# A decoder layer on one core: last attention batch and routing interleaved with the shared feed-forward, in two SBUF arenas

## The chip, the core and the metric

One core of one Trainium2 chip runs the whole program. The metric is the device time of one execution in microseconds. The kernel before takes 2518.64 us (median of 3 runs, 2513.01 to 2520.37).

## The reference

x is (8, 512, 512) in fp32. The layer is three residual blocks, each on a layer norm of x:

```python
x = x + attn(layernorm(x))    # causal, 16 heads; left = latent @ head_mats, scores = left @ latent.T (rank 64), values 32 wide per head
x = x + xattn(layernorm(x))   # 16 heads over 77 context rows
x = x + ffn(layernorm(x))
# ffn: shared = (silu(x @ sw1) * (x @ sw3)) @ sw2                        (hidden width 1024)
#      s = sigmoid(x @ router_w.T); the 2 best of 8 experts by s + bias; gates = s of the two / their sum
#      routed = sum over the two of gate * (gelu(x @ ew1[e]) @ ew2[e])    (hidden width 512)
```

## The kernel before

Every large product is made in three fp16 matmuls (high x high, high x low, low x high), so each fp32 value is held as a high and a low half: ScalarE writes the high half, VectorE (or GpSimd) the low one. All waits are written out as semaphores; each engine runs its own list in order. There are four stages, each ended by a barrier of all engines.

**Attention** (`build_attention`). It runs in turns. A turn has 64 steps, k = 0 to 63: 16 heads of 4 query tiles of batch b. In a step TensorE makes the scores of tile k (`score_tile`), VectorE their maximum (`max_tile`), ScalarE two exponentials (`exp_tile`, fp32 and fp16), GpSimd the low half (`split_probs`), SyncE issues a DMA that transposes both halves, and TensorE multiplies tile k - 6 with the values (`values_tile`, `LAG` = 6). There are 3 score banks, so scores of k wait for the exponentials of k - 2. Between these stand *jobs*, placed by the tables `REST_STEPS` (output projection, cross-attention, third layer norm and router logits of the batch before, b - 1) and `AHEAD_STEPS` (transposes, latent and values of the batch after). A job's halves are made one step later on ScalarE and VectorE. The `left` jobs, one for each head, go to the emptiest of four steps ahead of that head. `XN2_STEP`, `XN3_STEP` are the steps at which ScalarE normalises for the second and third layer norm (four instructions, behind a chain from job `o` or `xo` through VectorE and GpSimd).

Turn 0 has heads and `ahead` only; turns 1 to 6 have everything; turn 7 has heads and `rest`; turn 8 has `rest` alone: the jobs of the last batch, with no head work between them.

**Routing** (first block of `build_ffn`). ScalarE takes the sigmoid of the logits, VectorE runs a chain of dependent small operations that picks the experts and gives each token a slot, TensorE makes two prefix matmuls in it, and SyncE, ScalarE, GpSimd and VectorE load and split the shared weights.

**Shared feed-forward** (second block). Eight groups of 512 tokens; in each TensorE makes 192 matmuls of 512 columns for the hidden layer (`bank[f % 2]`, `bank[2 + f % 2]`) and 96 for the output, 2304 in all. Meanwhile GpSimd loads and splits 13 of the 16 expert matrices, and scatters the slot table.

**Routed experts** (`build_routed`). 72 tiles of 128 rows are gathered, multiplied by their expert's two matrices, and added to the output by indirect DMA.

## Time and profile before

| | us |
|---|---|
| median of 3 runs | 2518.64 (2513.01 to 2520.37) |
| profiled execution, its own time | 2513.82 |
| its span | 2512.0 |
| TensorE busy | 2065.9 (82%) |
| VectorE, ScalarE, GpSimd busy | 1200.7, 1039.3, 961.7 |
| mean granted TensorE clock | 0.918 |

Busy time is the time in which an engine had an instruction in flight. Matmuls overlap each other, so the distance from one start to the next is the price of one, and not its duration. The granted clock is a share of 2.4 GHz: 1.00 is that, 0.50 is 1.2 GHz. The profiled execution is 4.8 us under the median.

### The profile page before, as it was taken

What the parts mean: (1) busy time and instruction counts of PE and PEld (TensorE: products, weight loads), DVE (VectorE), ACT (ScalarE), POOL (GpSimd) and SP (SyncE); (2) the same over time, 40 slices, a digit from 0 to 9 for tenths busy, and PEclk for the clock granted to TensorE, in tenths of its full rate; (3) what the DMA queues carried; (4) which work ended last, traced back from release to release, by engine and by line L of the source; (5) the groups of instructions that cost most, each with busy time, mean ns of one, the idle gap of its engine ahead of it and who ended that gap; (6) DMA issues with size and microseconds to landing.
All of it is one profiled execution on the core that took longest, in us unless ns stands there. A gap on an engine that the chain in (4) does not pass through costs nothing. (4 is left out here: it accounts for less than half of the span.)

```text
span 2512.0 us, 47811 instructions
## 1 busy us (share of the span) xinstructions
PE 2065.9 (82%) x15882; PEld 1161.3 (46%) x15883; DVE 1200.7 (48%) x2462; ACT 1039.3 (41%) x2024; POOL 961.7 (38%) x964
## 2 busy tenths in 40 slices
PE   4578878868878788778776753999999989999997
PEld 2344544544544445545444441444444445555553
DVE  4446756656656567567565444223222233333332
ACT  3655655656655556556565222211111122222221
POOL 3754343343343352343343105755500114444442
PEclk9778989989989889899898876999999989999999
DMA  5462453463453543633536018234311124455453
GB/s 185 77 120 56 73 142 53 72 140 62 96 111 63 120 91 63 149 59 72 129 69 137 2 59 149 52 119 131 103 50 50 50 96 83 86 85 90 84 88 60
DMA packets 425583, 224.43 MB, mean 89 GB/s; under 512 B 373688, under 2 KB 373688, under 8 KB 423328
## 3 DMA queue, kind: packets, MB, share of 16 engines
q1 hardware_dynamic: 385440, 128.16, 25.7%
q0 software_dynamic: 21712, 51.46, 10.3%
q10 hardware_dynamic: 18224, 42.16, 5.1%
q8 instruction: 116, 1.90, 0.3%
q14 instruction: 91, 0.75, 0.1%
HBM read 84.98 MB, written 52.83 MB: 55 GB/s over the span
## 5 line engine op out<-in xcount | busy, mean ns | idle before, releaser
L453 POOL TENSOR_TENSOR probs<-probs 128x128 f16<-128x128 f32 (+3 forms) x512 | 403.6, 791 | 711.2 <-ACT probs L553 711.0
L551 ACT ACTIVATE probs<-score_bank,neg_max 128x128 f32<-128x128 f32 (+3 forms) x512 | 269.6, 527 | 203.4 <-DVE neg_max L725 181.9
L725 DVE TENSOR_REDUCE neg_max<-score_bank 128x1 f32<-128x128 f32 (+3 forms) x512 | 242.8, 479 | 80.7 <-PE score_bank L895 77.7
L553 ACT ACTIVATE probs<-score_bank,neg_max 128x128 f16<-128x128 f32 (+3 forms) x512 | 270.7, 529 | 0.0
L1327 PE MATMUL ffn_bank<-experts,w 128*128 128x512 f16 x512 | 194.9, 381 | 34.3 <-PEq L1052 34.3
L1571 PE MATMUL ffn_bank<-experts,w 128*128 x576 | 219.5, 381 | 4.2 <-DVE w L1510 2.6
L1572 PE MATMUL ffn_bank<-experts,w 128*128 x576 | 219.5, 381 | 0.0
L1573 PE MATMUL ffn_bank<-experts,w 128*128 x576 | 219.5, 381 | 0.0
L893 PE MATMUL score_bank<-latents,left 128*128 128x128 f16 (+3 forms) x512 | 165.1, 323 | 59.8 <-DVE left L283 45.2
L907 PE MATMUL y_bank<-values_of,probsT 128*128 128x33 f16 x1280 | 156.3, 184 | 70.3 <-DMA probsT<-probs 61.2
L1448 POOL DMA_INDIRECT out<-w,rows x72 | 113.5, 1577 | 246.1 <-DVE w L1526 207.4
L1262 ACT ACTIVATE gate<-ffn_bank 128x512 f32<-128x512 f32 x64 | 38.2, 597 | 384.9 <-PE ffn_bank L1329 376.0
L1328 PE MATMUL ffn_bank<-experts,w 128*128 128x512 f16 x512 | 194.8, 380 | 0.0
L1329 PE MATMUL ffn_bank<-experts,w 128*128 128x512 f16 x512 | 194.7, 380 | 0.0
L907 PEld LDWEIGHTS y_bank<-values_of,probsT 128*128 128x128 f16 x1280 | 119.1, 100 | 123.5 <-DMA probsT<-probs 73.6
L1478 ACT ACTIVATE w<-ffn_bank 128x512 f16<-128x512 f32 x72 | 43.0, 597 | 316.0 <-PE ffn_bank L1561 316.0
L894 PE MATMUL score_bank<-latents,left 128*128 128x128 f16 (+3 forms) x512 | 168.7, 329 | 0.0
L1291 DVE SCALAR_TENSOR_TENSOR gate<-ffn_bank,gate 128x512 f32<-128x512 f32 x64 | 44.3, 692 | 256.9 <-PE ffn_bank L1329 256.9
L909 PE MATMUL y_bank<-values_of,probsT 128*128 128x33 f16 x1280 | 151.9, 180 | 5.7 <-issue 5.7
L908 PE MATMUL y_bank<-values_of,probsT 128*128 128x32 f16 x1280 | 151.7, 180 | 0.0
L1517 DVE TENSOR_TENSOR w<-ffn_bank,w 128x512 f16<-128x512 f32 x72 | 49.8, 692 | 200.4 <-ACT w L1478 200.4
L283 DVE SCALAR_TENSOR_TENSOR left<-job_bank,left 64x512 f16<-64x512 f32 x128 | 88.9, 694 | 86.2 <-ACT left L493 83.0
(276 smaller groups left out, 5205.4 us busy)
## 6 DMA issues: line engine op xcount, KB each, us to landing
experts<-in_ew POOLq DMA_DIRECT2D x13, 1024.0 KB, 5.9
probsT<-probs SPq DMA_TRANSPOSE x512, 2.8
x_res<-in_x ACTq DMA_DIRECT2D x8, 1024.0 KB, 9.6
x<-x_res ACTq DMA_DIRECT2D x8, 1024.0 KB, 4.4
xn<-xn ACTq DMA_DIRECT2D x8, 1024.0 KB, 5.1
xn_transposed<-xT ACTq DMA_DIRECT2D x8, 1024.0 KB, 5.4
experts<-xn_transposed SPq DMA_DIRECT2D x8, 1024.0 KB, 4.9
experts<-x SPq DMA_DIRECT2D x8, 1024.0 KB, 5.7
```

Source lines behind the costliest of these rows:

```text
L453: nc.gpsimd.tensor_tensor(low_of(probs16, j), probs_of(j), high_of(probs16, j), ALU.subtract).then_inc(probs_low, 1)
L551: nc.scalar.activation(probs_of(k).rearrange("p n t -> p (n t)"), src, ACT.Exp, bias=bias, scale=1.0).then_inc(exp_done, 1)
L553: nc.scalar.activation(high_of(probs16, k).rearrange("p n t -> p (n t)"), src, ACT.Exp, bias=bias, scale=1.0).then_inc(exp_done, 1)
L725: nc.vector.tensor_reduce(neg_max[:, k % STEPS:k % STEPS + 1], score_bank[k % BANKS][:, 0:n], AX_X, ALU.max, negate=True).then_inc(max_don ...
L894: nc.tensor.matmul(out[:, 0:n], lhs, t.latent[:, 1, 0:n], start=False, stop=False)
L907: nc.tensor.matmul(out, ph, values[:, 0, u, h % H, :], start=(u == 0), stop=False)
L1327: nc.tensor.matmul(out_bank, w[:, 0, c, fs], xt(0, c), start=(c == 0), stop=False)
L1328: nc.tensor.matmul(out_bank, w[:, 0, c, fs], xt(1, c), start=False, stop=False)
L1329: last = nc.tensor.matmul(out_bank, w[:, 1, c, fs], xt(0, c), start=False, stop=(c == KT - 1))
L1571: nc.tensor.matmul(bank_[:], lhs[:, 0, c], w(0, c), start=(c == 0), stop=False)
L1572: nc.tensor.matmul(bank_[:], lhs[:, 0, c], w(1, c), start=False, stop=False)
L1573: last = nc.tensor.matmul(bank_[:], lhs[:, 1, c], w(0, c), start=False, stop=(c == KT - 1))
```

## The change

1. All SBUF buffers are views into two arenas, `dead` (buffers that are dead once the last heads are done) and `field` (the 16 expert slots, of which several hold attention buffers before). PSUM is one list of 8 banks. So shared feed-forward, routing and attention can be in one block, with no barrier between them.
2. The shared feed-forward is cut into 192 *units* of 12 matmuls (8 groups of 16 hidden and 8 output units). TensorE runs unit k behind the jobs of step k of turn 8, and the other 128 units after that turn. Hidden units of `w1` share one bank, those of `w3` have two, the outputs two.
3. The six 1 MB pieces of the shared weights are loaded, split and written back to DRAM (`sw_split`), one in each of turns 1 to 6: load at step 25 and store at step 48 on SyncE's queue, high half on ScalarE at step 46, low half on VectorE at 47. Four of the split pieces are read back at step 12 of turn 7 by ScalarE's queue, two in turn 8 by SyncE's.
4. The routing chain goes on VectorE a few operations at a time, behind units 64 and on; GpSimd then scatters the slot table. The 16 expert matrices are split by ScalarE and VectorE in quarters, one quarter behind each of units 68 to 131, no longer by GpSimd; four go through DRAM (`late_split`).
5. `REST_STEPS`, `AHEAD_STEPS` and the steps of the layer norms are new for all turns.

```diff
+DEAD = {"x_in": 0, "x1T": 8192, "wv": 16384, "values0": 24576, "probs16": 33024, "probs": 43264, "left": 48384, "probsT": 50432,
+        "values1": 60672, "latents": 69120, "head_mat": 73216, "w_basis": 77312}
+SHARED = {"w1": 0, "w3": 16384, "w2": 33024, "gT": 50432, "gate": 69120}
...
+FIELD = {"x_res": 0, "xn": 1, "xT": 2, "yT": 3, "qT": 4, "c_probsT": 5, "xwq": 6, "xwk": 7, "xwv": 8, "xwo": 9, "wo": 14, "y": 15}
+FIELD_SMALL_AT = 10 * SLOT
+RAW_SLOTS = (12, 13)
+GROUP_XT_SLOT, X2_SLOT = 14, 15
...
-    "ctxT": (2,),
-    "k": (4,),
-    "cv": (6,),
-    "yT": (8, 8, 9, 9),
-    "o": (11, 11, 12, 12),
-    "x2T": (16, 17, 17, 18),
-    "q": (20, 21, 22, 23),
-    "cs": (23, 23, 24, 25, 26, 27, 29, 30, 33, 33, 35, 35, 39, 39, 40, 41),
-    "cpT": (27, 28, 29, 30, 32, 32, 34, 35, 38, 38, 40, 42, 44, 44, 45, 46),
-    "cy": (29, 32, 34, 37, 40, 43, 46, 49),
-    "y2T": (51, 52, 52, 52),
-    "xo": (54, 54, 55, 55),
+    "ctxT": (0,),
+    "k": (2,),
+    "cv": (3,),
+    "yT": (6, 6, 7, 8),
+    "o": (10, 10, 11, 12),
+    "x2T": (15, 15, 16, 16),
+    "q": (20, 20, 21, 22),
+    "cs": (23, 23, 24, 25, 26, 26, 29, 30, 31, 31, 35, 36, 39, 39, 40, 41),
+    "cpT": (28, 28, 30, 30, 32, 32, 34, 38, 38, 38, 42, 42, 43, 44, 45, 46),
+    "cy": (29, 32, 36, 39, 42, 43, 46, 49),
+    "y2T": (51, 51, 52, 52),
+    "xo": (55, 56, 56, 57),
     "x3T": (60, 60, 61, 61),
     "logits": (63,)}
 
 AHEAD_STEPS = {
-    "x1T": (13, 14, 15, 19),
-    "latent": (24,),
-    "v": (28, 36, 42, 48),
-    "left": (61,)}
+    "x1T": (19, 19, 21, 21),
+    "latent": (22,),
+    "v": (28, 37, 44, 49),
+    "left": (60,)}
...
+PIECE_LOAD_STEP, PIECE_STEP, PIECE_STORE_STEP = 25, 46, 48
+WEIGHTS_STEP, FIRST_XT_STEP = 12, 56
+GROUP_UNITS = 24
+UNITS = B * GROUP_UNITS
+EXPERT_UNIT, POSITIONS_UNIT = 68, 72
+LATE = (12, 13, 14, 15)
+EXPERT_ORDER = (6, 7, 8, 9, 10, 11, 0, 1, 2, 3, 12, 13, 14, 15, 4, 5)
...
-K_LOW_STEP, XN2_STEP, XN3_STEP = 6, 14, 57
-CONTEXT_STEP, LOADS_STEP, X2_STORE_STEP, XN_STORE_STEP = 25, 1, 57, 60
-RES_BIAS_STEPS, X1_BIAS_STEPS, NORMALISE_STEPS = (6, 7, 8, 9), (19, 20, 21, 22), (10, 11, 11, 12)
-LN2_SCALE_STEP, LN3_SCALE_STEP, LN1_SCALE_STEP = 13, 56, 10
+K_LOW_STEP, XN2_STEP, XN3_STEP = 4, 14, 59
+CONTEXT_STEP, LOADS_STEP, X2_STORE_STEP, XN_STORE_STEP = 32, 1, 59, 60
+RES_BIAS_STEPS, X1_BIAS_STEPS, NORMALISE_STEPS = (4, 6, 8, 9), (18, 20, 21, 22), (9, 10, 12, 13)
+LN2_SCALE_STEP, LN3_SCALE_STEP, LN1_SCALE_STEP = 13, 57, 9
...
+                def shared_piece(t, j):
+
+                    if j == PIECE_LOAD_STEP:
+                        sp.wait_ge(job_ready, t.done(("q", NG - 1)))
+                        sp.dma_start(piece_raw, piece_of(ffn.sw, t.b)).then_inc(piece_loaded, 16)
+                    if j == PIECE_STORE_STEP:
+                        sp.wait_ge(piece_low, t.b)
+                        sp.dma_start(piece_of(ffn.sw_dram, t.b), piece_split.rearrange("p h n -> p (h n)")).then_inc(piece_stored, 16)
...
+                        sp.wait_ge(y_ready, B * H * TT)
+                        sp.wait_ge(piece_stored, 7 * 16)
+                        ffn.sp_start(sp)
+                        sp.wait_ge(job_ready, t.done(("yT", KT - 1)))
+                        sp.wait_ge(x2_stored, B * 16)
+                        ffn.sp_load_x2(sp, 0)
+                        sp.wait_ge(job_ready, t.done(("o", TT - 1)))
+                        sp.wait_ge(xT_stored, B * 16)
+                        ffn.sp_load_xT(sp, 1)
+                        for u in range(H * TT):
+                            ffn.sp_unit(sp, u)
+                        for s in (x2_stored, xn_stored, xT_stored):
+                            sp.wait_ge(s, (B + 1) * 16)
+                        sp.wait_ge(job_done, t.jobs + len(t.order))
+                        for u in range(H * TT, UNITS):
+                            ffn.sp_unit(sp, u)
+                        ffn.sp_end(sp)
...
+                        act.wait_ge(job_ready, t.jobs)
+                        act.wait_ge(y_ready, t.b * (H * TT))
+                        act.wait_ge(piece_stored, 5 * 16)
+                        ffn.load_hidden_weights(act)
...
+                        if k == WEIGHTS_STEP:
+                            load_shared(t)
+                        if t.heads and not t.ahead and k == FIRST_XT_STEP:
+                            act.wait_ge(job_ready, t.done(("cy", 2 * TT - 1)))
+                            ffn.load_first_xT(act)
+                        if t.rest and t.ahead and k == PIECE_STEP:
+                            act.wait_ge(piece_loaded, b * 16)
+                            act.wait_ge(job_ready, t.done(("cs", TT * NG - 1)))
+                            nc.scalar.activation(piece_split[:, 0], piece_raw, ACT.Copy, scale=WSCALE).then_inc(piece_high, 1)
...
+                        if not t.heads and 1 <= k <= H * TT:
+                            ffn.act_unit(act, k - 1)
...
+                ffn.act_sigmoid(act, job_done, jobs_in_all)
+                for u in range(H * TT, UNITS):
+                    ffn.act_unit(act, u)
+                    ffn.act_expert(act, u)
...
+                    if t.rest and t.ahead and k == PIECE_STEP + 1:
+                        wait_apart(dve, piece_high, t.b, dve_waits)
+                        low(piece_split[:, 1], piece_raw, WSCALE, piece_split[:, 0]).then_inc(piece_low, 1)
...
+                routing = ffn.dve_routing(dve)
+                for u in range(H * TT, UNITS):
+                    ffn.dve_unit(dve, u)
+                    ffn.dve_expert(dve, u)
+                    next(routing, None)
...
+                        if not t.heads:
+                            if k == 0:
+                                pe.wait_ge(exp_done, B * H * TT * 2)
+                            if k == 2 * FT:
+                                pe.wait_ge(y_normed, B * H)
+                            ffn.pe_unit(pe, k)
...
+                for u in range(H * TT, UNITS):
+                    ffn.pe_unit(pe, u)
+                    if u == POSITIONS_UNIT:
+                        ffn.pe_positions(pe)
...
-POOL_PIECES = (0, 1, 2)
...
-                    for n in range(4):
-                        piece_high(act, n)
...
-                        pool.dma_start(raw_tile, matrix(m).rearrange("(a p) c -> p a c", p=P)).then_inc(mat_loaded, 16)
-                        pool.wait_ge(mat_loaded, 16 * n + 16)
-                        nc.gpsimd.tensor_scalar(raw_tile, raw_tile, WSCALE, 0.0, ALU.mult, ALU.add).then_inc(mat_step, 1)
-                        pool.wait_ge(mat_step, 2 * n + 1)
-                        nc.gpsimd.tensor_copy(experts[:, m, 0], raw_tile).then_inc(mat_step, 1)
-                        pool.wait_ge(mat_step, 2 * n + 2)
-                        nc.gpsimd.tensor_tensor(experts[:, m, 1], raw_tile, experts[:, m, 0], ALU.subtract).then_inc(mat_done, 1)
...
+            if w == 0:
+                wait(pe, self.silu_done, n)
+                bank, weights = self.hidden_bank[0][0], self.w1
+            else:
+                wait(pe, self.g_done, n - 1)
+                bank, weights = self.hidden_bank[1][n % 2], self.w3
+            x, fs = self.group_xT[g], slice(f * P, f * P + P)
+            for c in range(KT):
+                nc.tensor.matmul(bank[:], weights[:, 0, c, fs], x[:, 0, c], start=(c == 0), stop=False)
+                nc.tensor.matmul(bank[:], weights[:, 0, c, fs], x[:, 1, c], start=False, stop=False)
+                last = nc.tensor.matmul(bank[:], weights[:, 1, c, fs], x[:, 0, c], start=False, stop=(c == KT - 1))
```

TensorE's order at the third layer norm of the last batch. Before, the output projection `xo` ends (L781 to L783), 16 transposes of the normalised rows follow, then the router's products:

```order
L781 MATMUL job_bank<-xwo,yT 128x512
L782 MATMUL job_bank<-xwo,yT 128x512
L783 MATMUL job_bank<-xwo,yT 128x512
L799 MATMUL job_bank<-ident,xn 128x128 x16
L781 MATMUL job_bank<-router,xT 128x8
L782 MATMUL job_bank<-router,xT 128x8
L783 MATMUL job_bank<-router,xT 128x8
```

After, all buffers are called `field`, `dead` and `bank`. L1463 to L1465 are matmuls of a hidden unit, L946 are the transposes of two of the four jobs:

```order
L1463 MATMUL bank<-field,dead 128x512
L1464 MATMUL bank<-field,dead 128x512
L1465 MATMUL bank<-field,dead 128x512
L946 MATMUL bank<-field 128x128 x8
L1463 MATMUL bank<-field,dead 128x512
L1464 MATMUL bank<-field,dead 128x512
L1465 MATMUL bank<-field,dead 128x512
```

The 16 transposes stand in two pairs of jobs with a unit of 12 matmuls between and behind them, where nothing stood between before.

ScalarE's order in the middle of the last batch's turn. Before: q with its bias (L522), exponentials of the cross-attention (L544) and copies of transposed probabilities (L493):

```order
L531 ACTIVATE xn<-x_res,shift,rstd 128x512 x4
L493 ACTIVATE xT<-job_bank 128x512 x4
L522 ACTIVATE qT<-job_bank,q_bias 128x512 x4
L544 ACTIVATE c_probs<-c_probs 128x1232
L493 ACTIVATE c_probsT<-job_bank 77x512 x4
L544 ACTIVATE c_probs<-c_probs 128x1232
L493 ACTIVATE c_probsT<-job_bank 77x512 x4
L544 ACTIVATE c_probs<-c_probs 128x1232
```

After: L633 is q, L657 the cross-attention's exponential, L600 the copies, L1286 the silu and L1281 the high half of a unit:

```order
L633 ACTIVATE field<-bank,field 128x512 x4
L1286 ACTIVATE dead<-bank 128x512
L657 ACT_TABLE_LOAD
L657 ACTIVATE field<-field 128x1232
L1286 ACT_TABLE_LOAD
L1286 ACTIVATE dead<-bank 128x512
L1281 ACTIVATE dead<-dead 128x512
L600 ACTIVATE field<-bank 77x512 x2
L1286 ACTIVATE dead<-bank 128x512
L1281 ACTIVATE dead<-dead 128x512
```

Silu and exponential alternate, and each change of function has an ACT_TABLE_LOAD: 8 of them around the four exponentials of this turn, 1 ahead of the first silu, and 2 around the sigmoid of the routing.

ScalarE's order at the third layer norm of turn 7, where heads still run. Before: L531 normalises, L493 is the high half of the last head's `left`, L551 and L553 are the exponentials of a step:

```order
L551 ACTIVATE probs<-score_bank,neg_max 128x128
L553 ACTIVATE probs<-score_bank,neg_max 128x128
L591 DMA x<-x_res 128x4x512
L531 ACTIVATE xn<-x_res,shift,rstd 128x512 x4
L493 ACTIVATE left<-job_bank 128x512
L551 ACTIVATE probs<-score_bank,neg_max 128x256
L553 ACTIVATE probs<-score_bank,neg_max 128x256
L551 ACTIVATE probs<-score_bank,neg_max 128x384
L553 ACTIVATE probs<-score_bank,neg_max 128x384
```

After: L600 is `left`'s high half, L644 normalises, L664 and L666 are the exponentials:

```order
L664 ACTIVATE dead<-bank,field 128x256
L666 ACTIVATE dead<-bank,field 128x256
L600 ACTIVATE dead<-bank 128x512
L664 ACTIVATE dead<-bank,field 128x384
L666 ACTIVATE dead<-bank,field 128x384
L721 DMA x<-field 128x4x512
L644 ACTIVATE field<-field 128x512 x4
L664 ACTIVATE dead<-bank,field 128x512
L666 ACTIVATE dead<-bank,field 128x512
L726 DMA xn<-field 128x4x512
```

The high half of `left` has moved ahead of the normalising, which it stood behind.

## Rows read from the trace of the kernel before

**Rows 1.** Busy time by stage: stretch, its length, engines' busy us (instructions), PEclk, DMA share, GB/s

```profile
869.20:1043.20 174.00, 136.63 (x1409) 86.17 (x1409) 111.93 (x253) 101.98 (x208) 66.95 (x82) 0.91 0.47 94
...
1371.60:1499.40 127.80, 83.92 (x680) 53.57 (x676) 58.16 (x125) 35.95 (x57) 14.39 (x14) 0.78 0.14 42
1499.40:1548.70 49.30, 0.61 (x2) 0.13 (x2) 27.04 (x62) 9.34 (x6) 21.77 (x13) 0.50 1.18 208
1548.70:2047.00 498.30, 498.23 (x2302) 225.49 (x2303) 125.74 (x162) 80.92 (x133) 181.08 (x118) 1.00 0.24 78
2047.00:2058.40 11.40, 2.70 (x12) 1.69 (x10) 4.78 (x6) 3.04 (x3) 4.13 (x4) 0.64 0.32 115
```

**Rows 2.** TensorE in order of time, last turn and routing; [idle before <- releaser]

```profile
1381.04 0.21 PE L907 MATMUL y_bank<-values_of,probsT 128*128 128x33 f16 x1 [4.04 <-DMA probsT<-probs]
1492.77 3.65 PE L799 MATMUL job_bank<-ident,xn 128*128 128x128 f32 x16 [7.18 <-ACT xn L531]
1548.78 0.59 PE L1327 MATMUL ffn_bank<-experts,w 128*128 128x512 f16 x1 [34.33 <-PEq L1052]
```

**Rows 3.** TensorE in order of time: neighbours, whose starts give a price at full clock

```profile
1429.10 0.29 PE L782 MATMUL job_bank<-k_diag,qT 128*128 128x308 f16 x1
1429.23 0.29 PE L783 MATMUL job_bank<-k_diag,qT 128*128 128x308 f16 x1
...
1480.03 0.38 PE L783 MATMUL job_bank<-xwo,yT 128*128 128x512 f16 x1
1480.24 0.38 PE L781 MATMUL job_bank<-xwo,yT 128*128 128x512 f16 x1
...
1498.00 0.17 PE L781 MATMUL job_bank<-router,xT 128*128 128x8 f16 x1
1498.03 0.17 PE L782 MATMUL job_bank<-router,xT 128*128 128x8 f16 x1
```

**Rows 4.** The chain that ended last, routed stage: start, us, what

```profile
2076.73 0.44 PE ffn_bank L1561 x4
```

**Rows 5.** ScalarE and VectorE in order of time: exponential, table load, sigmoid, routing's ends, 128x2048 splits

```profile
1433.03 1.23 ACT L544 ACTIVATE c_probs<-c_probs 128x1232 f32<-128x1232 f32 x1 [4.95 <-DVE c_probs L683]
...
1502.20 1.28 ACT L1055 ACT_TABLE_LOAD   x1 [5.16 <-PEq L389]
...
1503.50 0.42 ACT L1055 ACTIVATE experts<-logits 128x256 f32<-128x256 f32 x1
...
1505.96 0.43 DVE L1123 TENSOR_TENSOR experts<-experts,bias_row 128x256 f32<-128x256 f32 x1 [6.39 <-DMA bias_row<-in_r_bias]
...
1531.73 0.20 DVE L1180 CAST tile_expert<-ef 128x72 int32<-128x72 f32 x1
...
2053.14 1.91 ACT L1464 ACTIVATE experts<-w 128x2048 f16<-128x2048 f32 x1 [10.78 <-PEq L1203]
...
2055.08 2.29 DVE L1503 SCALAR_TENSOR_TENSOR experts<-w,experts 128x2048 f16<-128x2048 f32 x1 [6.62 <-ACT experts L1464]
```

**Rows 6.** ScalarE and VectorE groups of the shared stage, the costliest groups of the page

```profile
L1262 ACT ACTIVATE gate<-ffn_bank 128x512 f32<-128x512 f32 x64 | 38.2, 597 | 384.9 <-PE ffn_bank L1329 376.0
L1291 DVE SCALAR_TENSOR_TENSOR gate<-ffn_bank,gate 128x512 f32<-128x512 f32 x64 | 44.3, 692 | 256.9 <-PE ffn_bank L1329 256.9
```

**Rows 7.** TensorE in order of time, two stalls of a steady turn

```profile
919.22 0.66 PE L799 MATMUL job_bank<-ident,xn 128*128 128x128 f32 x4 [2.64 <-ACT xn L531]
...
1034.45 0.28 PE L893 MATMUL score_bank<-latents,left 128*128 128x128 f16 x1 [5.94 <-DVE left L283]
```

**Rows 8.** Waits for the transposing DMA at a start of a turn (690 to 720), us, times, longest

```profile
PE y_bank L907 <- DMA probsT<-probs: 8.0, 5, 3.8
```

**Rows 9.** The same in the first turn (0 to 150)

```profile
PE y_bank L907 <- DMA probsT<-probs: 17.1, 7, 5.3
```

**Rows 10.** DMA issues: KB each, median us from issue to landing

```profile
x<-x_res ACTq DMA_DIRECT2D x8, 1024.0 KB, 4.4
...
experts<-in_sw SPq DMA_DIRECT2D x6, 1024.0 KB, 15.1
```

More of the change, by code:

```diff
@@ L25 @@
 XSCALE = float(HD) ** -0.5 / (WSCALE * WSCALE)
-NE = 8
+NE, TOPK = 8, 2
+F = 1024
+FT = F // P
+N = B * T
+TILES = N // P
+SLOT_TILES = -(-(TOPK * N // P + NE - 1) // 2) * 2
+NM = 2 * NE
 STEPS = 2 * TT
@@ L224, in build_attention @@
         latents = sb("latents", [P, 2, 2, T], F16)
-        values_of = sb("values_of", [P, 2, 2, TT, H, VW], F16)
+        values_of = [sb(f"values{parity}", [P, 2, TT, H, VW], F16) for parity in range(2)]
         left = sb("left", [P, 2, T], F16)
@@ L413, in body @@
                             transpose_probs(t, j)
+                            if t.rest and t.ahead:
+                                shared_piece(t, j)
+                    else:
[16 more added lines that the diff above has]
+                        ffn.sp_end(sp)
                 turns(sp, body)
@@ L513, in job @@
                     elif name == "x3T":
+                        if i == 0 and t.ahead:
+                            act.wait_ge(piece_low, t.b)
                         ins = copy_high(xT[:, 0, i], src[:])
@@ L567, in load_context, with load_shared @@
                     act.dma_start(ctx_sb[:], of_batch(ctx_in, t.b, "s c")).then_inc(ctx_loaded, 16)
+                def load_shared(t):
+                    if t.heads and not t.ahead:
+                        act.wait_ge(job_ready, t.jobs)
+                        act.wait_ge(y_ready, t.b * (H * TT))
+                        act.wait_ge(piece_stored, 5 * 16)
+                        ffn.load_hidden_weights(act)
                 def body(t):
@@ L764, in body @@
                         between(t, k)
+                        if not t.heads and 1 <= k <= H * TT:
+                            ffn.dve_unit(dve, k - 1)
                 for tile in range(TT):
@@ L1594, in _ @@
                 x_transposes(0, 1)
-                pe.wait_ge(x_slot_low, 1)
+                for s in late_loaded:
+                    pe.wait_ge(s, 16)
                 def ordered(i, k):
@@ L1643 @@
     columns = lambda v: v.reshape(NG, P).T
+    pieces = lambda w: w.reshape(2, w.shape[0] // (2 * P), P, w.shape[1]).transpose(0, 2, 1, 3).reshape(2, P, -1)
     arrays = {
```

793 lines of the change are left out of this document (414 added, 379 removed).

## The prediction

> **What bounds the kernel now.** I read the stretches by stage first, then TensorE's own list in order of time, then the other engines where TensorE waits. In the stretches [rows 1] the reader is to look at TensorE's busy time against the length, and at the granted clock. From 1548.7 to 2047.0 (shared feed-forward) TensorE is busy for 498.23 of 498.30 us at clock 1.00: 2304 matmuls at 216 ns, which nothing but fewer matmuls can shorten. The stage ahead of it is the opposite. The last batch's turn (1371.6 to 1499.4) takes 127.8 us with TensorE busy for 83.9 at a mean clock of 0.78, and the routing (1499.4 to 1548.7) takes 49.3 us with TensorE busy for 0.6. Its list shows why [rows 2]: it waits 4.04 us for a transposing DMA, 7.18 us for the third layer norm's chain, and 34.33 us for the barrier at the end of the routing. A steady attention turn (174.0 us, clock 0.91) is mixed: TensorE is busy for 136.6 us and waits in small pieces. The change puts work that needs only TensorE's time (64 units) into the gaps of the last turn, and the routing behind units, so the terms are: what the two poor stages cost beyond their matmuls, what goes back into attention for it, and the seam to the routed stage.
>
> **The merged stretch.** Before, from 1371.6 to 2047.0: 675.4 us. After, if TensorE never waits, it is the 498.3 us of the 2304 matmuls plus the jobs of turn 8 at full clock. Their prices are distances between starts [rows 3]: 216 ns for 512 columns, 130 ns for 308, 27 ns for the smallest; four fp32 transposes take 0.44 us [rows 4]. Counted in the code: o, q, xo 48 each and cv 13 of 512 columns, 157 x 0.216 = 33.9; cs 48 x 0.130 = 6.2; 132 transposes (ctx 4, four layer transposes of 16, cpT 64), 33 x 0.44 = 14.5; and 339 small ones (k 48, cy 192, logits 48, remaining values 51) x 0.027 = 9.2. The sum is 63.8 us. The small ones have 77 columns at most, so their bound above is twice the price (+9). That gives 498.3 + 63.8 = 562.1 us, **113.3 us less**, if the clock is 1.00.
>
> What stays as a wait in it. The chains of turn 8 lie under units. A unit is 12 x 0.216 = 2.6 us. Between the last `xo` (step 57) and the first third-norm transpose (step 60) stand three units, 7.8 us, against a chain of 7.18 [rows 2]; the second norm has steps 12 to 15, the same. The wait for the DMA has units of its own ahead of it. TensorE starts unit 0 after the last exponential of the heads: about 1 us.
>
> ScalarE is the engine that can be late. The hidden units of `w1` share one bank, so the silu must be done before the next `w1` unit two steps on: one unit and two steps' jobs, some 4 us. Around each of the four exponentials ScalarE has a table load of 1.28, the exponential of 1.23, a second load of 1.28 [rows 5], and the silu of 0.60 [rows 6], 4.4 us, and a copy or two of 0.6 between. I charge 1.5 us each, 6 in all; 0 to 12. In the trace the sigmoid starts 1.30 us behind the start of its table load, so that the load is the whole price there [rows 5]. The Trainium skill ("ScalarE: Activation LUTs", What ACT_TABLE_LOAD costs) puts a switch at 2.66 us, with a drain of 1.38 beside the 1.283 of the load, and tells authors to batch calls by table set, which this order does not do. By it the eight switches in the turn would be 11 us dearer, and the merged stretch up to that much longer. By that one row the trace does not agree, though ScalarE was idle ahead of it.
>
> VectorE carries the routing. Its chain runs from 1505.96 to 1531.93, 26 us [rows 5], now over some 20 units (64 to 83), which take 52 us. There it also has 4 output additions, 6 x 2 operations of a group's hidden part and 16 quarters of experts: 28 operations of 0.69 [rows 6] or less, 17 us. 43 of 52 is filled, but in the hidden part of the group 12 units (31 us) hold some 17 us of chain and 15 of the rest, with one unit of slack. I charge 3 us; 0 to 8. The matrices' quarters cost ScalarE and VectorE 1.91/4 and 2.29/4 [rows 5], under a unit of 2.6, and GpSimd, which was alone with them, is off this path. A matrix of 1 MB has five units, 13 us, to land; the pieces of the same size took 15.1 when several were loaded at once and other 1 MB transfers 4.4 [rows 10]. Hidden; 0 to 4 if it comes late once. Waits in all: 1 + 6 + 3 = **10 us** (1 to 25). Net of this stretch: -103.
>
> **The seam.** The last matmul's addition, the store of 1 MB and the barrier stay. What goes is the last matrix's split between barrier and first product, 1.91 on ScalarE and then 2.29 on VectorE with the low halves queued behind it [rows 5]; of the 11.4 us [rows 1] the first product then comes **2 us** earlier (0 to 4).
>
> **What attention pays.** (a) Each of turns 1 to 6 has one 128x2048 copy on ScalarE and one split on VectorE at steps 46 and 47. Nearest rows: 1.91 and 2.29 [rows 5], 4.2 us in series. Steps there hold little TensorE work, and scores of k wait for the exponentials of k - 2, so a late maximum is felt two steps on. What is queued behind them are the exponentials of step 46 and the maximum of 48, and TensorE's scores of 48 to 50 wait for those. I take half: 2.0 us x 6 = **12** (0 to 25). (b) The same turns move 2 MB more. The load stands in SyncE's queue between transposes 25 and 26. Values are needed six steps after scores, some 16 us (6 x 174.0/64) [rows 1], and 1 MB lands in 4.4 us by the store of the same size [rows 10]; I take 0.5 us a turn, **3** (0 to 20). (c) Step 12 of turn 7 reads 4 MB back on ScalarE's queue. The nearest rows are the starts of turns: 8.0 us of waits for transposes with 2 to 3 MB in flight [rows 8], 17.1 with all of the weights' loads in the first turn [rows 9]. I take **8** (0 to 17), nearer to the first since those loads begin together with others. The Trainium skill ("DMA: Bandwidth & Descriptors", Issuing engines are not separate DMA queues) says that transfers from all engines run on the same 16 DMA engines and interleave; that speaks against a free load on ScalarE's queue, and the waits of 8.0 at a turn's start, where the loads are on that queue too, agree.
>
> (d) The new steps change seven turns. Two stalls tell what can move [rows 7]. Before, 5.94 us are spent on head 15's `left`, whose high half stands behind the third normalising on ScalarE. After, it stands ahead of it. But the transposes at step 60 then wait for the chain of 7.18 us [rows 2] with three light steps under it (some 2.5 us), so the wait is late by 4.7: a gain of about 1. At the second norm the `x1T` jobs, which lay between `o` and `x2T`, have moved to steps 19 to 21, and `x2T` is a step earlier: 2.64 us becomes some 4, a loss of about 1.5. I take **0**, and -3 to +3 for each of seven turns, -21 to +21.
>
> **Sum.** Against the profiled execution's own time, 2513.8: 2513.8 - 113.3 + 10 - 2 + 12 + 3 + 8 + 0 = 2431.5. That execution is 4.8 us under the median of the runs shown (spread 7.4). I say **2432 us**, a ratio of 0.966.
>
> **Rivals.**
> *The steps help more than the pieces cost.* Each turn loses 3 us of its stalls (of 8.6 in the two rows [rows 7]), the pieces lie in slack: 2431.5 - 21 - 12 = 2399. For it: a stall also costs clock (0.91 in a turn, 1.00 in the shared stage [rows 1]). Against: the chains that make the stalls are the same. Chance 0.15.
> *The merged stretch is not TensorE's.* ScalarE's switches at the full 12, VectorE's routing at 8, small jobs at twice, matrices late by 4: 2431.5 + (25 - 10) + 9 = 2456. For it: the single bank. Against: waits are bridged by two banks elsewhere. Chance 0.12.
> *A table switch costs twice its load* when ScalarE is busy on both sides: 8 x 1.28 [rows 5] = 10 more on TensorE, 2442. For it: TensorE waits for each silu. Against: the one row. Chance 0.05. (This is the Trainium skill's rule of "ScalarE: Activation LUTs", What ACT_TABLE_LOAD costs.)
> *Attention pays the upper ends of (a) to (c):* 25 + 20 + 17 against 23, +39: 2470. For it: VectorE and ScalarE are in the chain of every step. Against: both are idle for over a third of a steady turn [rows 1]. Chance 0.13.
> *The clock does not rise.* The 64 units among small jobs run at 0.92, as a turn does: (166 + 64)/0.92 - 230 = 20 more, 2452. Chance 0.05.
> *Slower than before.* The load in SyncE's queue holds up transposes 26 and on in each of turns 1 to 6. It decides from (82 + 3)/6 = 14 us a turn: landing in 15.1 us [rows 10] with nothing of it under the lag, and the store likewise, would be 30 x 6 = 180, 2609. Against: 16 us of lag. Chance 0.02.
> *The units don't fill the gaps,* since they stand behind waits themselves (silu for the single bank): then turn 8 keeps its 127.8 - 83.9 = 44 us, and only the routing is saved: 2475. Chance 0.02.
>
> My forecast has 0.46. The range that holds 8 in 10 goes from the first rival's time to just short of the third's, and leaves out the half of each that lies beyond, and the last two: 2398 to 2468. Faster 0.97, within 0.3% (about what a measurement tells from no change) 0.01, slower 0.02.
>
> **What would show it.** After: a stretch of about 572 us from the last logits of turn 7 to the last shared matmul, TensorE over 0.97 busy at clock 1.00 from its first units; waits of TensorE for silu of 1 to 2 us near the four exponentials; a steady turn of 174 + 2.5 us; transposing-DMA waits in turn 7 behind step 12. I am wrong if a steady turn moves by more than 4 us, if the stretch exceeds 590, or if the seam grows.

## The result, and the profile after

| | before | after |
|---|---|---|
| median, us (spread) | 2515.85 (2513.01 to 2520.37) | 2313.08 (2305.25 to 2315.07) |
| profiled execution: time, span | 2513.8, 2512.0 | 2315.07, 2313.3 |
| TensorE's mean granted clock | 0.918 | 0.950 |

The ratio is 0.919 [0.916, 0.921]: 8.1% less time where I had forecast 3.4%. The direction was right, the time lies 85 us below the low end of the range. A second series of the changed kernel gave 0.919 [0.916, 0.921] as well.

The first reading is by stage, as in [rows 1]. The ends of the stages are the starts of the instruction that writes a batch's `logits`, at the end of each turn. Stretch, length, busy time (instructions) of TensorE, its weight loads, VectorE, ScalarE and GpSimd, granted clock, DMA share, GB/s, of the kernel after:

```profile
808.90:976.40 167.50, 133.69 (x1410) 86.88 (x1409) 112.03 (x252) 104.35 (x210) 68.61 (x82) 0.92 0.56 109
976.40:1136.00 159.60, 131.32 (x1411) 84.47 (x1409) 110.90 (x252) 104.31 (x210) 68.07 (x82) 0.94 0.56 115
1282.20:1512.20 230.00, 229.13 (x1439) 118.63 (x1436) 93.10 (x178) 72.58 (x114) 15.25 (x14) 0.99 0.20 64
1282.20:1851.70 569.50, 563.92 (x2987) 269.85 (x2983) 221.53 (x408) 155.02 (x261) 83.96 (x87) 1.00 0.38 101
```

The last shared matmul and the first routed one by line (count: min/median/max ns, first and last start), after:

```profile
L1478 PE MATMUL bank<-dead x256: 377/379/379, 1346.5 to 1851.3; 128*128 128x512 f16 x128
L1690 PE MATMUL bank<-field,dead x576: 379/379/634, 1860.5 to 2298.6; 128*128 x192
```

The last batch's turn with its 64 units (third row) is full: 229.13 of 230.00 us, where the turn alone was busy for 83.92 of 127.80 [rows 1]. The units take 64 x 12 x 0.216 = 166 us, so turn 8 costs 64.0 us beyond them. The whole stretch from the last logits of turn 7 is 569.5 us instead of 675.4 (fourth row).

The first two rows are the surprise. The turn that took 174.0 us [rows 1] takes 167.5, and its successor 159.6 where it took 174.4. Yet these turns received work (a piece of the shared weights each), and my sum gave them 2.5 us more.

The books over the span, cut at the starts of the same instructions (the last shared matmul started at 2047.35 before):

| part | before | after | difference | predicted |
|---|---|---|---|---|
| start to the last logits of turn 7 | 1371.6 | 1282.2 | -89.4 | +23 |
| to the last shared matmul | 675.8 | 569.1 | -106.7 | -103 |
| to the first routed product | 11.1 | 9.2 | -1.9 | -2 |
| to the end | 453.6 | 452.8 | -0.8 | 0 |

So one row is wrong, by 112 us, and it is attention.

### The profile page after: what moved, and what is told of

Read it like the earlier page. It is cut to its first block and busy times, and to the rows that moved or that the text cites. A ratio compares the mean times of both kernels' runs of the same rounds, so it can differ in the third digit from the quotient of the medians.

```text
span 2313.3 us, 47788 instructions
## 1 busy us (share of the span) xinstructions
PE 2005.7 (87%) x15882; PEld 1148.0 (50%) x15883; DVE 1211.5 (52%) x2526; ACT 1083.1 (47%) x2094; POOL 836.5 (36%) x906
## 5 line engine op out<-in xcount | busy, mean ns | idle before, releaser
L558 POOL TENSOR_TENSOR dead<-dead 128x128 f16<-128x128 f32 (+3 forms) x512 | 412.2, 812 | 603.6 <-ACT dead L666 603.6
L664 ACT ACTIVATE dead<-bank,field 128x128 f32<-128x128 f32 (+3 forms) x512 | 270.2, 528 | 174.5 <-DVE field L864 159.3
L666 ACT ACTIVATE dead<-bank,field 128x128 f16<-128x128 f32 (+3 forms) x512 | 271.3, 530 | 0.0
L864 DVE TENSOR_REDUCE field<-bank 128x1 f32<-128x128 f32 (+3 forms) x512 | 241.3, 475 | 44.5 <-PE bank L1042 42.2
L356 DVE SCALAR_TENSOR_TENSOR field<-bank,field 77x512 f16<-77x512 f32 (+2 forms) x272 | 178.8, 679 | 154.4 <-ACT field L600 152.9
L928 PE MATMUL bank<-field 128*128 128x512 f16 (+4 forms) x800 | 224.9, 307 | 31.4 <-DVE field L818 24.5
L929 PE MATMUL bank<-field 128*128 128x512 f16 (+4 forms) x800 | 224.2, 306 | 0.0
L930 PE MATMUL bank<-field 128*128 128x512 f16 (+4 forms) x800 | 224.2, 306 | 0.0
L1690 PE MATMUL bank<-field,dead 128*128 x576 | 219.1, 380 | 2.3 <-DVE dead L1636 1.6
L1691 PE MATMUL bank<-field,dead 128*128 x576 | 219.0, 380 | 0.0
L1692 PE MATMUL bank<-field,dead 128*128 x576 | 218.8, 380 | 0.0
L1463 PE MATMUL bank<-field,dead 128*128 128x512 f16 x512 | 194.7, 380 | 5.3 <-ACT dead L1286 4.7
L600 ACT ACTIVATE field<-bank 77x512 f16<-77x512 f32 (+2 forms) x272 | 154.2, 592 | 94.0 <-PE bank L946 37.7
L1464 PE MATMUL bank<-field,dead 128*128 128x512 f16 x512 | 194.8, 380 | 0.0
L1465 PE MATMUL bank<-field,dead 128*128 128x512 f16 x512 | 194.7, 380 | 0.0
L1601 ACT ACTIVATE dead<-bank 128x512 f16<-128x512 f32 x72 | 43.0, 597 | 316.0 <-PE bank L1680 316.0
L1040 PE MATMUL bank<-dead 128*128 128x128 f16 (+3 forms) x512 | 161.4, 315 | 32.3 <-DVE dead L356 15.6
L600 ACT ACTIVATE dead<-bank 128x512 f16<-128x512 f32 x200 | 118.3, 603 | 138.9 <-PE bank L968 57.8
L946 PE MATMUL bank<-field 128*128 128x128 f32 x512 | 103.0, 361 | 85.2 <-ACT field L644 56.2
```

The costliest lines, as they stand in the source:

```text
L356: return nc.vector.scalar_tensor_tensor(out, in_, scale, high, ALU.mult, ALU.subtract)
L558: nc.gpsimd.tensor_tensor(low_of(probs16, j), probs_of(j), high_of(probs16, j), ALU.subtract).then_inc(probs_low, 1)
L600: return nc.scalar.activation(out, in_, ACT.Copy, scale=scale)
L664: nc.scalar.activation(probs_of(k).rearrange("p n t -> p (n t)"), src, ACT.Exp, bias=bias, scale=1.0).then_inc(exp_done, 1)
L666: nc.scalar.activation(high_of(probs16, k).rearrange("p n t -> p (n t)"), src, ACT.Exp, bias=bias, scale=1.0).then_inc(exp_done, 1)
L864: nc.vector.tensor_reduce(neg_max[:, k % STEPS:k % STEPS + 1], score_bank[k % BANKS][:, 0:n], AX_X, ALU.max, negate=True).then_inc(max_don ...
```

## The experiments

**Where the 112 us come from: the steps alone, and all but the steps.** The kernel before with the new `REST_STEPS`, `AHEAD_STEPS` and the steps of the layer norms, and nothing else of the change:

```diff
 REST_STEPS = {
-    "ctxT": (2,), "k": (4,), "cv": (6,), "yT": (8, 8, 9, 9), "o": (11, 11, 12, 12),
+    "ctxT": (0,), "k": (2,), "cv": (3,), "yT": (6, 6, 7, 8), "o": (10, 10, 11, 12),
...
-K_LOW_STEP, XN2_STEP, XN3_STEP = 6, 14, 57
+K_LOW_STEP, XN2_STEP, XN3_STEP = 4, 14, 59
```

> The kernel before with REST_STEPS, AHEAD_STEPS and all step constants of the changed kernel, and nothing else. Theory 1 (the new steps made attention shorter, by 89 us from the first turn to the last logits of turn 7, pieces included): about 2515 - 90 to 105 = 2410 to 2425, with steady turns of 158 to 165 us. Theory 2 (the arenas, with other addresses and one list of PSUM banks, made it shorter): within 10 of 2515, steady turns of 174 to 177.

Measured: 2402.56 us, ratio 0.958 [0.953, 0.962], 106 us less. The reverse, the changed kernel with the old tables and constants:

> The changed kernel with REST_STEPS, AHEAD_STEPS and the layer-norm step constants of before; arenas, pieces, units and routing as changed. Theory 1 (the steps): steady turns back at 174 to 180 us and 2313 + 90 to 115 = 2403 to 2428. Theory 2 (the arenas): 2303 to 2330.

Measured: 2405.21 us, 0.960 [0.955, 0.964], which is 0.041 of 2513 = 103 us more than the changed kernel. Both ways the new steps are worth over 100 us: what I had entered as 0, -21 to +21. In turns 1 to 6, taken from first exponential to first exponential, a turn fell from 175.6 us on average to 161.0, 14.6 us each; turn 7 fell by 9.4 and turn 0 by 7.7. Turn 8 fell by 5.1 (127.8 to 122.7, from logits to logits).

What a turn gains shows best in who waits for whom. The turn from 1043.2 to 1217.6 of the kernel before, waits of TensorE (line waited at <- engine, tile and line waited for: us in total, times, longest):

```profile
PE y_bank L907 <- DMA probsT<-probs: 6.1, 2, 3.2
PE score_bank L893 <- DVE left L283: 5.9, 1, 5.9
PE job_bank L781 <- DVE c_probs L683: 4.2, 6, 1.2
PE job_bank L781 <- DVE yT L283: 3.2, 1, 3.2
PE job_bank L799 <- ACT xn L531: 2.7, 1, 2.7
PE job_bank L858 <- ACT c_probs L544: 2.4, 2, 1.7
PE job_bank L781 <- DVE qT L678: 1.6, 1, 1.6
PE job_bank L858 <- DVE c_probs L683: 1.4, 2, 1.3
PE job_bank L799 <- DVE yT L283: 1.3, 2, 1.0
PE job_bank L820 <- DVE c_probsT L283: 1.2, 1, 1.2
```

The same turn with the new steps alone (965.1 to 1121.9):

```profile
PE job_bank L799 <- ACT xn L531: 8.0, 2, 4.7
PE job_bank L781 <- DVE c_probs L683: 3.9, 5, 1.2
PE y_bank L907 <- DMA probsT<-probs: 3.3, 1, 3.3
PE job_bank L858 <- DVE c_probs L683: 2.8, 4, 1.0
PE job_bank L799 <- DVE y L740: 2.2, 1, 2.2
PE score_bank L893 <- DVE left L283: 1.8, 1, 1.8
```

The two stalls on which I judged the tables are `left` and `xn`. Together they went from 8.6 to 9.8 us, about what I had said. What is gone are others: the waits for `yT` (3.2 and most of 1.3), for the exponential of the cross-attention (2.4), for `qT` (1.6), for `c_probsT` (1.2), and half of the DMA's. Against that, the wait for `c_probs` from VectorE at L858 doubled (1.4 to 2.8) and one for `y` is new (2.2). The stretches of these two turns add the second part. Before:

```profile
1043.20:1217.60 174.40, 136.77 (x1409) 84.77 (x1409) 110.84 (x253) 101.67 (x208) 66.67 (x82) 0.92 0.43 92
```

With the new steps alone:

```profile
800.40:965.10 164.70, 133.37 (x1409) 86.82 (x1409) 109.55 (x252) 102.67 (x209) 67.27 (x82) 0.91 0.50 99
965.10:1121.90 156.80, 131.22 (x1409) 85.08 (x1409) 108.58 (x251) 102.50 (x209) 66.88 (x82) 0.95 0.53 103
```

The first of them stands against the 174.00 of [rows 1]. In the two turns together TensorE's idle time fell from 75.0 us (348.4 - 273.4) to 56.9, by 18.1, and the busy time of the same 2 x 1409 matmuls from 273.4 to 264.6, by 8.8. Two thirds of the gain are waits. One third is the same work done in less time, with a granted clock of 0.95 instead of 0.92 in the second turn; in the first the clock was 0.91 in both and the busy time still 3.3 less, so not all of that third is the clock.

All six full turns say the same. Their length fell from 1053.6 to 966.1 us: TensorE's idle time from 222.9 to 170.4, by 52.5, and its busy time from 830.7 to 795.7, by 35.0. From the changed kernel with the old tables to the one with the new, it is 53.9 of idle and 22.6 of busy time. How much of the busy part is the clock can be told from the trace's records of the granted clock. TensorE had work in flight at the lower of its two levels (0.50, which is 1.2 GHz) for 166.9 us of these turns before and for 110.1 with the new steps, and for 141.6 and 109.6 us in the other pair. If work at that level lasts twice as long, which is an estimate, this makes 28 of the 35.0 us and 16 of the 22.6. The busy time with that half taken off is 747 us in both kernels with the old steps and 741 in both with the new ones, which speaks for the estimate and leaves 6 us without a cause.

**Which steps.** The tables in four groups of jobs, each with the constants that belong to it, on the kernel before; every other job keeps its old step:

```diff
# early steps
-    "ctxT": (2,), "k": (4,), "cv": (6,), "yT": (8, 8, 9, 9), "o": (11, 11, 12, 12),
+    "ctxT": (0,), "k": (2,), "cv": (3,), "yT": (6, 6, 7, 8), "o": (10, 10, 11, 12),
# first norm, latent, second norm, q
-    "x1T": (13, 14, 15, 19), "latent": (24,), "x2T": (16, 17, 17, 18), "q": (20, 21, 22, 23),
+    "x1T": (19, 19, 21, 21), "latent": (22,), "x2T": (15, 15, 16, 16), "q": (20, 20, 21, 22),
# cross-attention: cs, cpT too
-    "cy": (29, 32, 34, 37, 40, 43, 46, 49), "v": (28, 36, 42, 48),
+    "cy": (29, 32, 36, 39, 42, 43, 46, 49), "v": (28, 37, 44, 49),
-CONTEXT_STEP = 25
+CONTEXT_STEP = 32
# late steps
-    "y2T": (51, 52, 52, 52), "xo": (54, 54, 55, 55), "left": (61,),
+    "y2T": (51, 51, 52, 52), "xo": (55, 56, 56, 57), "left": (60,),
-XN3_STEP = 57
+XN3_STEP = 59
```

> The kernel before with only the new steps of ctxT, k, cv, yT, o (and K_LOW_STEP, RES_BIAS_STEPS). All new steps together gave -106 us (2509 to 2403), 14.6 us in each full turn. Theory A (the turn's start was bound by chains of the last batch's jobs, which now begin two steps earlier; steps 0 to 14 went from 48.0 to 42.4 us): -30 to -45. Theory B (one stall, head 15's left behind the third normalising, 5.94 us): 0 to -10 here.

> The kernel before with only the new steps of x1T, latent, x2T, q (and NORMALISE_STEPS, LN1_SCALE_STEP, X1_BIAS_STEPS). The prediction held that moving x1T out of the gap between o and x2T costs 1.5 us a turn: +10. By the segments of the turn (steps 14 to 26: 32.0 to 30.3 us, and some of 10 to 14) it gains: -10 to -30.

> The kernel before with only the new steps of cs, cpT, cy, v (and CONTEXT_STEP). Steps 26 to 50 went from 58.2 to 52.8 us with little less idle time of TensorE in long waits. If the order of these jobs alone did that: -30 to -40. If it was the same jobs shifted by a step: -10 to 0.

> The kernel before with only the new steps of y2T, xo, x3T, left (and XN3_STEP, LN3_SCALE_STEP, X2_STORE_STEP, XN_STORE_STEP). The prediction's account (left ahead of the normalising, but the chain's wait remains): -7 in all. By the segments (steps 50 to 64: 37.3 to 35.4 us): -10 to -16. Theory B (the one stall is the main gain): -40 or more.

| group | us | ratio | less, us |
|---|---|---|---|
| early | 2481.23 | 0.986 [0.984, 0.989] | 34 |
| first norm to q | 2487.46 | 0.988 [0.986, 0.991] | 28 |
| cross-attention | 2466.99 | 0.981 [0.978, 0.983] | 48 |
| late | 2495.66 | 0.991 [0.988, 0.994] | 19 |

Every group gains, so it is no single stall, and no single table entry. Where in a turn each gains is told by the mean lengths of four stretches in turns 1 to 6, in us (a step starts with its first exponential):

| new steps | steps 0 to 14 | 14 to 26 | 26 to 50 | 50 to 64 |
|---|---|---|---|---|
| none (before) | 48.0 | 32.1 | 58.2 | 37.3 |
| early | **42.6** | 32.2 | 57.6 | 37.5 |
| first norm to q | 46.0 | **30.5** | 57.4 | 37.4 |
| cross-attention | 47.6 | 32.3 | **52.3** | 37.3 |
| late | 46.7 | 31.9 | 57.7 | **35.8** |
| all | 42.4 | 30.4 | 52.8 | 35.4 |

Each group alone takes from its own stretch nearly what all together take there: 5.4, 1.6, 5.9 and 1.5 us a turn, 14.4 where all give 14.6. The four medians add up to 129 us where all together give 106. The excess lies outside the groups' own stretches, 2.7 us a turn in the second group and 2.0 in the late one. Whether it is one gain counted twice or a difference between single executions is not separated.

By the forecast the second group should have cost 10 us, since `x1T` no longer lies under the second norm's chain. That wait did grow (`xn`, from 16.1 to 32.1 us over six turns), and the group still gave 28 us. Two sizes were missed as well: the cross-attention gave 48 where I expected 30 to 40, the late steps 19 where I expected 10 to 16.

The largest gain is from the group that moves jobs by one to three steps inside the cross-attention and touches neither of my two stalls. It also moves the load of the context by seven steps, and that part was not measured alone. Steps 26 to 33, 34 to 41 and 42 to 49 of the turn of [rows 1], in the kernel before:

```profile
951.40:972.30 20.90, 16.65 (x183) 10.61 (x183) 14.80 (x35) 13.19 (x28) 6.32 (x8) 0.92 0.32 63
972.30:996.20 23.90, 19.23 (x234) 12.16 (x235) 17.14 (x42) 14.22 (x28) 6.32 (x8) 1.00 0.35 64
996.20:1009.50 13.30, 11.83 (x191) 8.39 (x188) 10.06 (x25) 10.71 (x24) 5.66 (x7) 1.00 0.45 81
```

and the same steps with the new steps alone:

```profile
881.20:899.80 18.60, 15.15 (x198) 10.62 (x197) 15.10 (x37) 13.34 (x29) 6.29 (x8) 1.00 0.42 85
899.80:917.90 18.10, 15.63 (x209) 9.93 (x205) 14.78 (x37) 13.57 (x27) 6.29 (x9) 1.00 0.46 78
917.90:933.50 15.60, 14.92 (x202) 9.83 (x202) 10.86 (x28) 11.14 (x26) 5.62 (x7) 1.00 0.40 73
```

The first two take 36.7 us instead of 44.8, the third, to which some of the work has moved, 15.6 instead of 13.3: 52.3 instead of 58.1. VectorE has the same 102 instructions in both. They stand more evenly after (37, 37 and 28, before 35, 42 and 25), and it is busy for 42.00 us before and 40.74 after, so its work did not shrink by what the turn gained. TensorE is idle for 6.6 us of them instead of 10.4. My reading, which no run isolates, is that the jobs' place decides how much of VectorE's work TensorE waits for.

**The pieces.** The changed kernel without the pieces' load, splits and store; the shared weights are read from other stored rows of the same size, so the values of the shared part differ:

```diff
-                        if t.rest and t.ahead and k == PIECE_STEP:
...
-                    if t.rest and t.ahead and k == PIECE_STEP + 1:
-                        wait_apart(dve, piece_high, t.b, dve_waits)
-                        low(piece_split[:, 1], piece_raw, WSCALE, piece_split[:, 0]).then_inc(piece_low, 1)
```

> The changed kernel without the load, the two splits and the store of a piece in turns 1 to 6; the shared weights are read from the stored transposed rows in their place (same size and type), so the shared feed-forward computes with other numbers. If the pieces cost what the prediction charged (15 us): 2298. If they lie in slack: 2308 to 2316. If they cost their upper ends (45): 2268.

Measured: 2292.04 us, 0.914 [0.910, 0.918]: 12 us less than the changed kernel by the ratios (0.0047 x 2513), 21 by the medians, 15.6 by the traces' turns 1 to 6 (163.0 against 160.4 us on average). The intervals of the two ratios overlap, so the size is uncertain by some us. I had charged 12 for the splits and 3 for the transfers. By the lengths of the steps the splits' place, steps 42 to 50, gives back 1.3 us a turn and the rest lies mostly at steps 0 to 6 and 56 to 64: about 8 and 8. TensorE's waits for the transposing DMA in turns 1 to 6, with the pieces and without:

```profile
PE bank L1054 <- DMA dead<-dead: 27.0, 16, 4.6
...
PE bank L1039 <- DMA dead<-dead: 17.4, 6, 4.3
```

They are 9.6 us longer (6.0 in the second series' trace), so the second 8 may be the transfers'. No run has one without the other. In idle time of TensorE over those six turns the pieces cost 13.1 us with the new tables (182.6 against 169.4) and 13.5 with the old (236.4 against 222.9 in the kernel before). In the second pair the length differs by 1.1 us only, since the kernel before happened to have more work at the lower clock (166.9 against 141.6 us).

Two variants of the pieces. Later, at steps 55 and 58:

```diff
-PIECE_LOAD_STEP, PIECE_STEP, PIECE_STORE_STEP = 25, 46, 48
+PIECE_LOAD_STEP, PIECE_STEP, PIECE_STORE_STEP = 25, 55, 58
```

> The changed kernel with the piece's splits at steps 55 and 56 and its store at step 58, where TensorE has the xo products and VectorE and ScalarE are busy for half the time, not at 46, 47 and 48. If the 8 us that steps 42 to 50 grew by over six turns are the splits standing alone between light steps: 6 to 10 us less than the changed kernel. Rival, that the splits now delay the third layer norm's chain, for which TensorE waits 3.3 us already: 0 to 12 us more.

Measured: 2304.02 us, 0.916 [0.914, 0.919]; its interval overlaps the changed kernel's, so whether the place matters stays open. And the same splits in quarters, over steps 46 to 49 on ScalarE and 47 to 50 on VectorE, with the store at step 51 instead of 48:

```diff
-                        if t.rest and t.ahead and k == PIECE_STEP:
+                        if t.rest and t.ahead and PIECE_STEP <= k < PIECE_STEP + 4:
...
+                            part = slice((k - PIECE_STEP) * 512, (k - PIECE_STEP) * 512 + 512)
-                            nc.scalar.activation(piece_split[:, 0], piece_raw, ACT.Copy, scale=WSCALE).then_inc(piece_high, 1)
+                            nc.scalar.activation(piece_split[:, 0, part], piece_raw[:, part], ACT.Copy, scale=WSCALE).then_inc(piece_high, 1)
```

> The changed kernel with each piece split in quarters of 512 columns, one at each of steps 46 to 49 on ScalarE and 47 to 50 on VectorE, and the store at 51. If what costs is one long instruction of 1.9 and 2.3 us in front of an exponential and a maximum: 5 to 8 us less than the changed kernel. If it is the work itself: the same within 3.

Measured: 2300.72 us, 0.915 [0.913, 0.918], against 2311.16 and 0.919 [0.916, 0.921] of the changed kernel on the same chip: 10 us less. The two intervals overlap by their edges (0.9163 to 0.9177), so this gain is likely, not certain. The traces agree with it: turns 1 to 6 take 161.1 us on average instead of 163.1, and steps 42 to 50 of them 15.7, where the changed kernel has 16.9 and the one without pieces 15.6. The waits for the transposing DMA also fell, from 23.4 to 17.7 us in those turns, and whether that is the quarters' doing or the later store's isn't separated. It is the lowest time of this study among kernels that compute everything.

**The merged stretch.** The changed kernel with all 192 units behind turn 8, none between its jobs (the first group's rows go into the slot of the others'):

```diff
-                            ffn.pe_unit(pe, k)
...
-                for u in range(H * TT, UNITS):
+                for u in range(UNITS):
                     ffn.pe_unit(pe, u)
```

> The changed kernel with all 192 units behind turn 8 and none between its jobs (the first group's rows are loaded into the slot of the others, after job o); routing, pieces and steps as changed. If the interleaving hides what the prediction says (127.8 us of turn 8 against 63.8 of matmuls): 2313 + 55 to 64 = 2368 to 2377. Rival: with the new steps turn 8 alone is much shorter than 127.8, so that units hide less: under 2350.

Measured: 2372.88 us, 0.944 [0.938, 0.949]: 0.025 of 2513 = 63 us more. Its turn 8 stands alone again:

```profile
1283.80:1408.60 124.80, 84.31 (x681) 52.91 (x678) 58.48 (x125) 37.11 (x58) 14.38 (x14) 0.81 0.26 76
```

124.8 us for what costs 64.0 beyond the units when interleaved: 60.8. By these rows the interleaving is worth what the forecast gave it.

The routing was moved separately: VectorE runs its whole chain ahead of unit 64 instead of an instruction or two behind each unit, and TensorE's products of the positions (`pe_positions`) stand ahead of that unit too.

```diff
-                routing = ffn.dve_routing(dve)
+                for _ in ffn.dve_routing(dve):
+                    pass
...
-                    next(routing, None)
```

> The changed kernel with VectorE's routing chain and the two prefix matmuls in one go ahead of unit 64. The chain takes 26 us on VectorE, TensorE waits for the prefix matmuls in its first half (some 9 us after the last logits) and then has at most a few units that don't need VectorE. If spreading the chain is what hides it: 12 to 26 us more than the changed kernel. If output units 64 to 71 cover it: under 10 more.

Measured: 2323.88 us, 0.924 [0.922, 0.927], 13 us more than the changed kernel in the same series. TensorE, from turn 8 to the routed stage, waits in that kernel:

```profile
PE bank L1485 <- DVE dead L1389: 7.6, 1, 7.6
...
PE bank L1475 <- DVE dead L1320: 6.0, 1, 6.0
PE bank L1462 <- ACT dead L1285: 2.6, 1, 2.6
```

L1485 are the positions' products, waiting for the chain; L1475 is the shared output product behind it. The first two, 13.6 us, are the undivided chain's, and about the 13 us that the kernel lost. The third is for silu and stands in the changed kernel too (4.7 us, below). What hides the other half of the chain's 26 us [rows 5] was not followed.

## Why the prediction was wrong, point by point

**The merged stretch: right.** Forecast 572 us, measured 569. Both experiments on it agree with the mechanism: without the interleaving the kernel loses 63 us, with the routing undivided 13. Its waits were forecast as 10 us. TensorE's waits from 1282.2 to 1860.6 after:

```profile
PE bank L1671 <- POOL dead L1560: 6.2, 1, 6.2
PE bank L1463 <- ACT dead L1286: 4.7, 3, 1.9
PE bank L1690 <- DVE dead L1629: 0.7, 1, 0.7
PE bank L1463 <- ACT dead L666: 0.6, 1, 0.6
PE bank L1005 <- ACT field L657: 0.3, 1, 0.3
```

The first and third lie in the seam. In the stretch 5.6 us are left: 0.6 for the last exponential of the heads (forecast 1), 4.7 for silu behind table loads (forecast 6, of 1 to 2 each), and nothing for the routing on VectorE or a late matrix (forecast 3).

The rival of dearer table switches can be judged, since here ScalarE is busy ahead of a load. ScalarE in order of time after, around the second exponential and, from 1404.94, its second load (start, us, idle before in brackets):

```profile
1400.99 0.60 ACT L1286 ACTIVATE dead<-bank 128x512 f32<-128x512 f32 x1 [1.95 <-PE bank L1465]
1401.61 1.28 ACT L657 ACT_TABLE_LOAD   x1
1402.90 1.23 ACT L657 ACTIVATE field<-field 128x1232 f32<-128x1232 f32 x1
...
1404.94 1.08 ACT L600 ACTIVATE field<-bank 77x512 f16<-77x512 f32 x2 [0.29 <-PE bank L1005]
1406.04 1.28 ACT L1286 ACT_TABLE_LOAD   x1
```

The load starts 0.02 us behind the end of the silu (1401.59) and the exponential 1.29 behind the start of the load; the same holds behind the copies (end 1406.02). The silu ahead of the load took 0.60 us, as it does where no load follows [rows 6]. So in these rows a switch costs its load and nothing besides. By the Trainium skill ("ScalarE: Activation LUTs", What ACT_TABLE_LOAD costs), which adds a drain of about 1.38 us to each, the eight switches would have made the stretch longer by up to 11 us, an estimate from that figure; these rows don't agree with it for this kernel.

**The seam: right.** 11.1 us became 9.2 (forecast 2 less). That the matrix's split is what went was not tested by a run.

**The splits and transfers of the pieces: the sum right, the shares not.** 15 charged, 12 to 21 measured. By place about 8 are the splits' (12 charged), and the other 8 may be the transfers' (3 charged).

**The read-back of 4 MB in turn 7: about 7 us too dear.** I charged 8. Turn 7 without it (and without pieces in the turns ahead) and with it differs little: 142.4 us from its first exponential to its last with the new steps alone, 143.5 after. From 1136 to 1282 TensorE waits for the transposing DMA once:

```profile
PE bank L1054 <- DMA dead<-dead: 1.3, 1, 1.3
```

where it had waited 8.0 us at a turn's start [rows 8]. The four loads and the transposes around them (KB each, median us to landing) were, first from 1155 to 1190, then the transposes alone that were issued from 1169.3 to 1177, while the loads were in flight:

```profile
dead<-sw_split ACTq DMA_DIRECT2D x4, 1024.0 KB, 9.4
dead<-dead SPq DMA_TRANSPOSE x13, 2.7
...
dead<-dead SPq DMA_TRANSPOSE x3, 12.1
```

The loads did hold the transposes up: the three beside them landed after 12.1 us at the median, about when the last of the loads did, where most took 2.7. That agrees with the Trainium skill ("DMA: Bandwidth & Descriptors", Issuing engines are not separate DMA queues), by which transfers from ScalarE's and SyncE's queues share the same DMA engines. What the forecast had wrong is what follows from it: the lag of six steps, some 14 us in this turn (6 x 143.5/63), just covers 12.1 us, and only 1.3 are left as a wait. The waits of [rows 8], my nearest rows, stand where both the stores of the turn before and its loads are in flight, and were no price for loads in the middle of a turn.

**The new steps, part (d): this is the step that failed.** The forecast entered 0 for it, with -3 to +3 for each of seven turns. Measured: -106 us alone, -14.6 for a full turn. With the pieces in it a steady turn still moved by 12.6 us (175.6 to 163.0), past the 4 us that I had named as a sign of being wrong. The two stalls moved as I had said: `left` 5.94 [rows 7] to 1.8 with a new wait for the third norm's transposes behind it (I had said 4.7, it is 3.29), the second norm 2.64 to 4.74 (I had said some 4). TensorE in order of time after, the same turn:

```profile
1018.88 1.51 PE L946 MATMUL bank<-field 128*128 128x128 f32 x6 [4.74 <-ACT field L644]
...
1124.20 0.23 PE L1040 MATMUL bank<-dead 128*128 128x128 f16 x1 [1.83 <-DVE dead L356]
1127.83 1.94 PE L946 MATMUL bank<-field 128*128 128x128 f32 x8 [3.29 <-ACT field L644]
```

The error is in "Two stalls tell what can move". They are 8.6 of some 37 us that TensorE idles in a turn, by [rows 1] itself (174.00 - 136.63 = 37.4), and the change touched nearly every job's step. The other 29 us were open to it, and beside them the busy time: 1409 matmuls took 136.6 us and not the 131 that the same instructions take at a granted clock of 0.95. A bound from these rows would have been up to 29 us a turn, not 3, and the range should have reached that far down. Part (d) also had no term for the clock. The first rival names it (a stall also costs clock), and by the estimate above it is 16 to 28 us over six turns. The rival "the steps help more than the pieces cost" had the right sign and, with 3 us a turn, a fifth of the size; it too was worked out from the two stalls alone. (In the recorded range, 2468 lies just short of the fourth rival's 2470; "the third's" is a slip.)

**The books close** within the spread: 2431.5 - 101 (the steps: 106, less the 5 that they give in turn 8, which the units now cover) - 7 (read-back) - 4 (merged stretch) - 0.8 (routed stage) = 2319, and the profiled 2315.07 leaves 4.

**What stays open** is why each group of steps gains what it does. Each gains in its own steps, and the waits that went are named above, but no experiment moved one job by one step. The clock's share of the busy time is an estimate.

## What to carry to other kernels

Price a table that sets the order of many small jobs by all idle time of TensorE in a turn (length less busy time) and not by a few stalls picked from it: here the two that I took held less than a quarter of it, moved as foreseen, and said nothing of the 106 us. Add that idle time gone can bring clock with it (here the busy time fell by 23 to 35 us over six turns). Then move the steps in groups and compare the lengths of stretches, which shows where each group gains. Where a stage is bound by chains across engines, put work that needs one engine alone between its steps (60 us here), and cut whatever else goes in there into pieces as long as its neighbours (quarters of a 128x2048 split, with the store three steps later: 10 us, likely).

## What was not expected of the hardware

Four loads of 1 MB held the transposes beside them up to 12.1 us instead of 2.7, and still cost TensorE about 1 us in all, since a lag of some 14 us stood between a transpose and its use. ScalarE's table load began 0.02 us behind a running stream of instructions, and its 1.28 us was the whole price.
